# Audio tower block: VectorE runs state 0 of the next batch before the residual of the last, which is added in two parts

### Which function is being tuned?

```python
h = relu((layernorm(x.reshape(8, 375, 512)) * gamma + beta) @ W.T + b)      # 512 -> 256
z = layernorm(h)
u, delta, BC = split(z @ W_in.T, 3)
u = causal_conv4(u) + conv_b;  delta = softplus(delta)
# for each state n: s_n[t] = s_n[t-1] * exp(delta[t] * A_n) + B_n[t] * u[t];  y[t] += C_n[t] * s_n[t]
h = h + (y + u * D) @ W_out.T                                              # the residual of this change
z = layernorm(h)
p = sigmoid(z @ Wg + bg);  w = p * (p > 0.5)
h = h + sum_e w[:, e] * (relu(z @ W1[e] + b1[e]) @ W2[e] + b2[e])
```

### Which lines change?

VectorE's batch no longer begins with the residual of the batch before. It begins with the drives, scans and the first weighing of state 0 and the first drive of state 1; then come the residual, in two parts (tiles 0 and 1 as soon as ScalarE has written these, then tile 2), and the begin of y, which writes over what the out projection read. The normalised rows come in state 1, between its two halves, for all batches. ScalarE makes the decays of states 0, 1 and 2 at steps -7, -5 and -3 (before: -5, -4 and -2); EARLY is 8 so that step -7 exists. The batch after the first has its low part, gate sum and gate rows in states 2, 3 and 5 (before: 1, 2 and 4).

```diff
--- before.py
+++ after.py
@@ -50,7 +50,7 @@
 
 
 
-AT_STATE, STATE_STEPS, EARLY = -4, 60, 6
+AT_STATE, STATE_STEPS, EARLY = -4, 60, 8
 
 AT_TOK, AT_T1 = (23, 27, 32), (33, 37, 43)
 AT_BC, AT_DELTA, AT_U = 45, (47, 48), (50, 52)
@@ -64,9 +64,9 @@
 X_HALVES, X_VAR, X_POWER = (1, 3, 5, 7, 9, 11), 12, 20
 TOK_SUM, H_STATS, H_ROWS = (15, 17, 20), (16, 18, 21), (18, 20, 23)
 H_POWER = (29, 33, 39)
-X2_ROWS, X2_LOW, GATE_SUM, GATE_ROWS = 0, 3, 4, 7
+X2_ROWS, X2_LOW, GATE_SUM, GATE_ROWS = 1, 3, 4, 7
 X2_POWER = 61
-FIRST_ROWS, FIRST_LOW, FIRST_GATE_SUM, FIRST_GATE_ROWS = 0, 1, 2, 4
+FIRST_LOW, FIRST_GATE_SUM, FIRST_GATE_ROWS = 2, 3, 5
 
 LOAD_X, LOAD_T, STORE = (3, 5, 7, 9, 11, 13), (2, 15, 18), 10
 
@@ -81,6 +81,11 @@
 
 def at_state(n):
     return AT_STATE + (n * STATE_STEPS) // NS
+
+
+def at_decay(n):
+
+    return (-7, -5, -3)[n] if n < 3 else at_state(n) - 1
 
 
 def at_add(n):
@@ -799,7 +804,7 @@
             def decays(b, s):
 
                 for n in range(NS):
-                    if s == at_state(n) - 1:
+                    if s == at_decay(n):
                         if n == 0:
                             if isinstance(b, int) and b == 0:
                                 act.wait_ge(S["a_ready_neg"], 1)
@@ -955,7 +960,7 @@
         @block.vector
         def _(dve):
             v = nc.vector
-            STEPS_OF_BATCH = 9
+            STEPS_OF_BATCH = 10
             count, base, within = [0], [0], [0]
 
             def step(ins):
@@ -1095,11 +1100,12 @@
             def residual(b, par):
 
                 dve.wait_ge(S["h0n_ready"], NT * (b + 1))
-                dve.wait_ge(S["out_ready"], 2 * (b + 1))
-                done(step(v.tensor_tensor(h0[par][:, :, :], h0[par][:, :, :], xh[:, :, :], ALU.add)))
-                for j in range(NT):
-                    n = step(v.bn_stats(st[:, j, :], h0[par][:, j, :]))
-                done(n)
+                for n, tiles in enumerate((slice(0, 2), slice(2, 3))):
+                    dve.wait_ge(S["out_ready"], 2 * b + n + 1)
+                    done(step(v.tensor_tensor(h0[par][:, tiles, :], h0[par][:, tiles, :], xh[:, tiles, :], ALU.add)))
+                    for j in range(NT)[tiles]:
+                        last = step(v.bn_stats(st[:, j, :], h0[par][:, j, :]))
+                done(last)
                 dve.sem_inc(S["dve_passed"], 1)
                 for j in range(NT):
                     n = step(v.bn_aggr(mv[:, j, :], st[:, j, :]))
@@ -1203,8 +1209,6 @@
             def batch(b, par, more, after):
 
                 soon = isinstance(b, int) and b == 1
-                if after:
-                    residual(b - 1, 1 - par)
                 drive(b, 0, 0)
                 for n in range(NS):
                     if n > 0:
@@ -1216,7 +1220,7 @@
                         x_variance(b + 1)
                     scan(b, n, 0)
                     drive(b, n, 1)
-                    if soon and n == FIRST_ROWS:
+                    if after and n == X2_ROWS:
                         residual_rows(b - 1, 1 - par)
                     for j in range(NT):
                         if more and n == TOK_SUM[j]:
@@ -1224,7 +1228,7 @@
                         if more and n == H_ROWS[j]:
                             normalise(b + 1, 1 - par, j)
                     weigh(b, n, 0)
-                    if n == 0:
+                    if n == 0 and not after:
                         y_begin(b)
                     if after and n == (FIRST_GATE_SUM if soon else GATE_SUM):
                         gate_sum(b - 1)
@@ -1242,14 +1246,15 @@
                             moments(b + 1, j)
                         if more and n == X_HALVES[RF * j + RF - 1]:
                             x_moments(b + 1, j)
-                    if after and not soon and n == X2_ROWS:
-                        residual_rows(b - 1, 1 - par)
                     if after and n == (FIRST_LOW if soon else X2_LOW):
                         rows_low(b - 1, 1 - par)
                     if after and n == (FIRST_GATE_ROWS if soon else GATE_ROWS):
                         gate_rows(b - 1)
                     if n < NS - 1:
                         drive(b, n + 1, 0)
+                    if after and n == 0:
+                        residual(b - 1, 1 - par)
+                        y_begin(b)
                     for t in BY_VECTOR:
                         if isinstance(b, int) and b == 0 and n == (place_of(t, TO_HIGH) - AT_STATE) * NS // STATE_STEPS + 1:
                             weight_low(t)
```

### What did one profiled run look like?

How to read it: one execution, slowest core, us unless ns; L and a number is a source line. 1 busy time by engine, 2 the same in 40 slices (tenths; PEclk the granted TensorE clock), 3 DMA queues, 4 the chain that set the end, 5 groups by cost and what they waited for, 6 DMA issues and landing times. The chain is left out here.

```text
span 1388.4 us, 27487 instructions
## 1 busy us (share of the span) xinstructions
PE 1261.6 (91%) x8572; PEld 906.9 (65%) x8572; DVE 1108.4 (80%) x1975; ACT 1095.4 (79%) x2021; POOL 1077.3 (78%) x1054
## 2 busy tenths in 40 slices
PE   6576658999999998999999999999999999999997
PEld 4233335677767776777677776777677766777775
DVE  3889779997999899998999799989999899920000
ACT  2799948788878887888788887888788888866674
POOL 1276647997989888887899788988888789965555
PEclk9657769999999999999999999999999999999999
DMA  8575524432443334342443244333434244300000
GB/s 263 154 220 160 175 54 119 111 101 57 116 111 98 88 84 116 97 100 71 119 109 93 58 115 112 98 88 81 115 96 100 60 105 110 96 1 12 1 1 12
DMA packets 99000, 134.57 MB, mean 97 GB/s; under 512 B 9700, under 2 KB 96167, under 8 KB 98846
## 3 DMA queue, kind: packets, MB, share of 16 engines
q1 hardware_dynamic: 92286, 122.23, 33.9%
q10 hardware_dynamic: 6560, 10.49, 2.2%
HBM read 128.84 MB, written 3.84 MB: 96 GB/s over the span
## 5 line engine op out<-in xcount | busy, mean ns | idle before, releaser
L617 PE MATMUL O<-w_hi,fa 128*128 128x256 f16 x3072 | 578.2, 273 | 34.8 <-POOL fa L1365 33.9
L1365 POOL TENSOR_TENSOR fa<-fa 128x375 f16<-128x375 f32 x512 | 448.6, 889 | 121.4 <-ACT fa L836 121.3
L1167 DVE TENSOR_TENSOR_SCAN V<-decay,V 128x375 f32<-128x375 f32 x492 | 458.2, 931 | 30.6 <-ACT decay L815 30.0
L834 ACT ACTIVATE fa<-Z,hb_s,zs 128x375 f32<-128x375 f32 x512 | 344.2, 672 | 151.0 <-PE Z L603 150.1
L1353 POOL TENSOR_TENSOR y<-y,hs 128x750 f32<-128x750 f32 x224 | 370.0, 1652 | 83.3 <-DVE hs L1180 83.2
L617 PE MATMUL O<-w_lo,fa 128*128 128x256 f16 x1536 | 419.1, 273 | 0.0
L617 PEld LDWEIGHTS O<-w_hi,fa 128*128 128x128 f16 x3072 | 301.0, 98 | 111.0 <-POOL fa L1365 53.4
L836 ACT ACTIVATE fa<-Z,hb_s,zs 128x375 f16<-128x375 f32 x512 | 344.9, 674 | 2.4 <-PE O L617 2.4
L815 ACT ACTIVATE decay<-dl,chan_s 128x374 f32<-128x374 f32 x512 | 283.9, 614 | 10.9 <-DVE V L1167 6.8
L1156 DVE TENSOR_TENSOR V<-brow,V 128x375 f32<-128x375 f32 x512 | 269.3, 526 | 17.1 <-DMA brow<-bc_kept 17.1
L1180 DVE TENSOR_TENSOR hs<-crow,V 128x375 f32<-128x375 f32 x492 | 262.9, 534 | 3.6 <-DMA crow<-bc_kept 3.3
(11 more groups left out here) (172 smaller groups left out, 1033.5 us busy)
## 6 DMA issues: line engine op xcount, KB each, us to landing
brow<-bc_kept SPq DMA_DIRECT2D x256, 187.5 KB, 3.1
crow<-bc_kept SPq DMA_DIRECT2D x256, 187.5 KB, 3.1
x_tok<-in_x SPq DMA_DIRECT2D x42, 125.0 KB
xu<-in_x_t SPq DMA_DIRECT2D x21, 250.0 KB, 3.5
fa<-in_w ACTq DMA_DIRECT2D x4, 1024.0 KB, 7.5
w_hi<-in_w ACTq DMA_DIRECT2D x3, 1024.0 KB, 7.7
w_lo<-in_w ACTq DMA_DIRECT2D x3, 1024.0 KB, 7.1
out<-fa SPq DMA_DIRECT2D x8, 375.0 KB
```

The costliest lines, as they stand in the source:

```text
L617: last = mm(O[:, b, cols], hp[hq][:, s % HR, t * P:t * P + 128], w2p[wp][:, e, j, :], start=(j == 0 and n == 0 and t != 1), stop=(j == HJ ...
L834: fn(h32[:, s % HR, :], Z[:, s % ZR, 0:T], ACT.Relu, **args)
L1167: v.tensor_tensor_scan(kept, decay[:, n % DR, h, :], drv[:, h, :], 0.0, ALU.mult, ALU.add).then_inc(S["scan_done"], 1)
L1365: g.tensor_tensor(hp[1][:, s % HR, 0:T], h32[:, s % HR, :], hp[0][:, s % HR, 0:T], ALU.subtract).then_inc(S["lo_done"], 1)
```

### How fast was the old version?

| what | before |
|---|---|
| device time, median of 3 (lowest to highest) | 1392.72 us (1387.93 to 1397.56) |
| the profiled execution: its time, its span | 1390.24 us, 1388.4 us |
| TensorE busy, whole span; 240 to 1200 us | 1261.6 us (91%); 925.1 of 960 us |
| VectorE busy, whole span; 240 to 1200 us | 1108.4 us (80%); 896.4 of 960 us |
| ScalarE, GpSimd busy, whole span | 1095.4 us (79%), 1077.3 us (78%) |
| VectorE scan, mean of one (x492) | 931 ns |
| VectorE drive, mean of one (x512) | 526 ns |
| VectorE weigh, mean of one (x492) | 534 ns |
| VectorE residual addition (x8), first and last start | 958 ns, 194.6 and 1227.7 us |
| VectorE idle before these eight | 46.5 us |

### Did it help?

Change in run time: -1.1%.

| what | before | changed |
|---|---|---|
| device time, median (lowest to highest), 4 runs each | 1395.12 us (1387.93 to 1397.56) | 1379.62 us (1373.43 to 1382.45) |
| ratio to before | | 0.9888, 95% interval 0.9862 to 0.9914 |
| the profiled execution: its time, its span | 1390.24 us, 1388.4 us | 1379.01 us, 1377.2 us |
| TensorE busy, 240 to 1200 us | 925.1 us | 933.6 us |
| VectorE busy, 240 to 1200 us | 896.4 us | 915.2 us |

A forecast was written before the change was run, and what follows sets the result against it. TensorE was taken to set the pace mid-run, held back indirectly by VectorE; 2.5 to 3 us saved in each of six batches (15 to 18 us) plus about 1 us in the first gave 1376 us, range 1366 to 1390.

The forecast's parts named there:

- The main cause: VectorE's idle time before six residual additions, 5.3 us each, 32.1 us in all, gets filled with work from state 0.
- The path: Between 240 and 1180 us TensorE waits 30.6 us for GpSimd's low halves; GpSimd waits 67.9 us for VectorE's weighed states.
- The idling at the power: At the residual, VectorE's rows come at 644.1 us but GpSimd's power ends at 645.3: some 1.2 us of new idling.
- The lead of about 4 us: VectorE enters state 1 up to 5.3 us earlier; after new idling at the power about 4 us per batch is left.
- What eats the rest: VectorE then meets decays and token rows that ScalarE makes at fixed steps, leaving 2.5 to 3 us per batch.
- The split of the residual: Two tiles of addition and statistics move into VectorE's gap, about 1.3 us of the 2.6 us up to the variance.
- The size: A gain of 2.5 to 3 us for each of six batches, 15 to 18 us.
- The 1 us for the first batch: A further gain of about 1 us in the first batch, besides that of the six batches.
- The strongest way to the other side: ScalarE reaches the first decay before VectorE's delta and blocks its relus: 2 us lost in seven batches, about 1407 us.

### Why was the prediction right, and where its steps missed?

**Outcome and range.** The forecast was 1376 us, 1366 to 1390, faster by over 1% as the likeliest. Measured were 1379.62 us, a ratio of 0.9888 with an interval of 0.9862 to 0.9914. The time lies in the range, 3.6 us above the middle.

**The main cause: right.** The residual is the addition of the out projection's result (xh) that VectorE makes once per batch; before, it stood idle in front of it until ScalarE had handed xh over. The forecast was that this idle time (5.3 us each, 32.1 us in six batches) would be filled with state 0 of the next batch, and that TensorE's waits for GpSimd's low halves (the fp16 remainders that its second matmul takes) would shrink by it. VectorE's idle time there fell to 1.7 us, TensorE's waits from 30.6 to 20.0 us between 240 and 1180 us. Over the six distances between the second and the last out projection the batch went from 148.3 to 146.3 us on average (889.94 and 877.86 us divided by six), and that is the whole gain; 10.8 of its 12.1 us are idle time of TensorE. That the order makes it (state 0 ahead of the residual, the normalised rows in state 1) is shown by two runs, which leave out other parts of the change: with only ScalarE's decays (its exponentials, one per state and half, which the scan needs) moved up the kernel took 1394.2 us beside 1393.1 us of before; with the whole change but the residual in one part it took 1379.6 us, as the changed kernel. The later places of the second batch's low part and gate rows were not tried alone. And that the gap was free room: with about 2.6 us of added statistics in the gap of before it took 1395.0 us beside 1393.1 us (ratio 1.0003, interval 0.9983 to 1.0023), while the same added in state 5 of the changed kernel took most of the gain away, 1390.0 us beside 1393.2 us, with TensorE's waits for GpSimd up from 20.8 to 28.9 us (240 us to the end).

**The path.** VectorE does not feed TensorE's experts. But GpSimd adds VectorE's weighed states to y in a fixed order with the low halves that TensorE's second matmul needs, and stands in its queue until VectorE is there. In the second of the six batches TensorE's first three waits fell from 2.87 to 0.74 us; from about 63 us behind the out projection on the two kernels wait alike, the changed one 2.3 us ahead. That is about the lead that VectorE still has at the scan of state 8 (2.2 us), and the batch is 2.3 us shorter.

**The idling at the power: right in kind, a little too large.** The forecast was 1.2 us per batch that VectorE would wait for GpSimd's power, which stands at a fixed step. Measured were 0.8 us in five of the six batches, and none in the third.

**The lead of about 4 us: right.** The scan of state 3 came 3.82 us earlier with respect to the out projection (19.28 us behind it, 23.10 us before) in the second of the six batches, and 3.5 to 4.1 us earlier in all six.

**What eats the rest: the step that missed in five batches of six.** The forecast let the 4 us shrink to 2.5 to 3 us because VectorE would meet decays and token rows that ScalarE makes at fixed steps. In the second of the six batches the wait for decays is 2.7 us in both kernels and the token sum takes 5.3 us in both. The lead went at the gate rows instead: four VectorE instructions on 24 elements per partition took 3.22 us instead of 1.96 us, since they now fell on other GpSimd instructions. The first took 1.65 instead of 0.69 us and ended, as before, 0.03 us behind the end of a GpSimd instruction. In three more batches it took 1.64 us, and these four gained 2.3 to 2.6 us each; in the sixth it took 3.08 us, and the gain was 1.2 us. With the residual in one part it took 0.78 us in one batch and 1.63 us in three others, and that batch was 1.0 to 1.4 us shorter than they. In the third batch what was forecast did happen: TensorE stood still for 2.9 us where its loop turns, the decays came 38.0 us behind the out projection as before, and VectorE, 3.4 us ahead, waited 2.94 us for them. That batch gained 0.8 us; two runs with VectorE's old order were 1.3 and 1.7 us slower there than the kernel before, so its size is not sure.

What holds the small instruction up is argued from where it ends; no run took GpSimd's instruction away. The Trainium skill, page "SBUF — State Buffer", section "Who interferes with whom", states that VectorE's tensor_scalar in a 2-port mode, and VectorE instructions with two SBUF inputs against a GpSimd instruction that reads SBUF, share a port pair that one of them holds for its whole instruction. The trace agrees in this: the tensor_scalar, SBUF to SBUF, took from 0.58 to 3.08 us in the changed kernel, while the drive, which has one of its inputs in PSUM, took 516 to 554 ns in all 512 cases. That this tensor_scalar ran in a 2-port mode no run shows by itself. The trace also shows it held for longer than one GpSimd instruction: it started at 519.32 us, one of GpSimd ended at 520.08 us, and it ended with the next, at 520.97 us. When the gate rows came later, behind the statistics added in state 5, they took 1.96 us again in the second batch. Which instruction an operation meets could not be read from a mean of the profile's page, which was my basis.

**The split of the residual: mis-sized.** The forecast counted about 1.3 us of additions and statistics as moved into the gap by it. With the residual in one part the kernel took 1379.6 us, and six batches 877.2 us against 877.9 us with the split. The last third of xh, which the variance needs, comes no earlier by it, and with the split VectorE waits 0.82 us for the power and has one more addition, where without it VectorE waits 1.73 us for the whole of xh and none for the power.

**The size.** 15 to 18 us in six batches were forecast, 12.1 us were measured: 2.0 us per batch instead of 2.5 to 3. Four batches came near the forecast with 2.3 to 2.6 us; the third and the sixth, with 0.8 and 1.2 us, make most of the shortfall. The 1 us for the first batch did not show in the profiled execution, which reached the second out projection 0.85 us later; but this stretch differed by 7 us among executions of the kernels run here, so that nothing is settled on it. That the middle of the forecast was missed by only 3.6 us is in part luck, as the loss that was put down to decays came for the most part from the gate rows.

**The strongest way to the other side did not happen where it counts.** It was feared that ScalarE would reach the first decay before VectorE has written delta and hold its relus. In the second of the six batches delta was written from 476.32 to 477.30 us and the first decay began at 481.17 us, without a wait. Only at the first boundary of all (185.28 us) did ScalarE wait 4.1 us for delta. It did so too with the decays alone moved up, where the next out projection came 142.9 us behind the first, as before: that wait cost nothing.

### What carries over to other kernels?

When the busiest engine waits for a helper, look for the engine that the helper waits for, and for a wait of that one at a fixed place in its order; work that can stand there without waiting is worth its length only as far as the lead lasts until the engines meet again. Set both traces on one event of the busiest engine and read the lead at several places behind it: the place where it drops names what took it. Do so for every batch; here one of the six lost it at another place. Before a piece is split to start earlier, check whether what it feeds stands at a fixed step of another engine.

### What did the runs show of the hardware that was not expected?

The same VectorE instruction on 125 x 24 elements from SBUF to SBUF took from 0.12 us (in the kernel with the statistics behind the residual) to 3.08 us (in the changed one), by the GpSimd instructions beside it; in the kernel before and in the changed one all sixteen ended 0.03 to 0.04 us behind the end of a GpSimd instruction. The reciprocal behind it, on the same elements, took 0.30 us each time. With VectorE some 3 us earlier against the out projection a batch so had 1.26 us more of busy time at the gate rows without any work being added there, and lost it again with VectorE 3 us later. VectorE stood idle for 2.3 us where its loop turns, once this was no longer hidden in a wait, and TensorE for 2.9 to 3.0 us where its own does.
